# Reordering the work inside a tile of a gated delta-rule attention layer on eight cores

**Profiler page.** How to read it: one execution, slowest core, us unless ns; L and a number is a source line. 1 busy time by engine, 2 the same in 40 slices (tenths; PEclk the granted TensorE clock), 3 DMA queues, 4 the chain that set the end, 5 groups by cost and what they waited for, 6 DMA issues and landing times.

```text
span 3391.9 us, 81100 instructions; the slowest of 8 cores (3382.3 to 3391.9 us)
## 1 busy us (share of the span) xinstructions
PE 2764.6 (82%) x31852; PEld 1678.9 (49%) x31946; DVE 1829.0 (54%) x2939; ACT 1402.7 (41%) x1746; POOL 730.4 (22%) x761
## 2 busy tenths in 40 slices
PE   4888888888888888875003479999999999999998
PEld 3565656655655655554003444444444444444444
DVE  2266666666666666666008954445545445545453
ACT  2544444544445544432354533333333333333332
POOL 2344444455444454443000000000000000000000
PEclk8999999999999989976555679999999999999999
DMA  8111111111111111001799800000000000000000
GB/s 121 28 38 44 37 39 46 44 44 43 39 38 46 44 45 41 26 27 40 245 332 313 296 30 26 26 26 26 19 26 25 19 26 26 26 26 25 26 26 19
DMA packets 131936, 206.73 MB, mean 61 GB/s; under 512 B 88528, under 2 KB 88528, under 8 KB 129520
## 3 DMA queue, kind: packets, MB, share of 16 engines
q1 hardware_dynamic: 122304, 184.68, 16.9%
q0 software_dynamic: 9264, 16.85, 3.4%
HBM read 167.95 MB, written 33.55 MB: 59 GB/s over the span
## 4 chain that ended last, share of the span: by engine, by line
PE 66%; DVE 12%; issue 9%; DMA 5%; ACT 3%; POOL 3%; SPq 1%; DVEq 0%; POOLq 0%; ACTq 0%
PE Fp L1039 13%; PE Fp L1057 13%; PE Fp L1046 13%; PE Gp L697 7%; PE Fp L859 3%; PE Gp L723 3%; DVE wtn L1317 3%; PE Gp L712 2%; DVE Ut L1156 2%; PE Gp L825 2%; PE Fp L866 2%; DVE wlo L1312 2%; PE Gp L1027 2%; PE Gp L763 2%; DMA wst<-wg 2%
## 5 line engine op out<-in xcount | busy, mean ns | idle before, releaser
L1039 PE MATMUL Fp<-wg,xqfm 128*128 128x512 fp8e4 x2048 | 485.5, 380 | 1.3 <-ACT xqfm L1589 1.3
L1046 PE MATMUL Fp<-wu,xqfm 128*128 128x512 fp8e4 x2048 | 484.6, 379 | 0.0
L1057 PE MATMUL Fp<-wd,hqfm 128*128 128x512 fp8e4 x2048 | 447.2, 379 | 0.0
L1604 ACT ACTIVATE sil<-Fp,xsc 128x512 f32<-128x512 f32 x256 | 175.8, 687 | 561.3 <-PE Fp L1039 561.3
L666 POOL TENSOR_TENSOR lnv<-lnv,mhalf 128x1 f32<-128x1 f32 x32 | 17.5, 548 | 1741.7 <-DVE lnv L1387 1741.7
L1347 DVE SCALAR_TENSOR_TENSOR h<-Fp,xsc,sil 128x512 f32<-128x512 f32 x256 | 192.1, 750 | 371.4 <-PE Fp L1046 368.6
L697 PE MATMUL Gp<-xfm,wqkvT 128*128 128x256 bf16 x2048 | 284.0, 299 | 64.9 <-ACT qkvs L1450 63.1
L1046 PEld LDWEIGHTS Fp<-wu,xqfm 128*128 128x128 bf16 x2048 | 200.7, 98 | 242.5 <-issue 1.6
L1057 PEld LDWEIGHTS Fp<-wd,hqfm 128*128 128x128 bf16 x2048 | 200.4, 98 | 241.4
L1039 PEld LDWEIGHTS Fp<-wg,xqfm 128*128 128x128 bf16 x2048 | 194.1, 98 | 207.3 <-issue 3.2
L697 PEld LDWEIGHTS Gp<-xfm,wqkvT 128*128 128x128 bf16 x2048 | 208.8, 106 | 111.2 <-issue 68.5
(11 more groups left out here) (209 smaller groups left out, 4506.5 us busy)
## 6 DMA issues: line engine op xcount, KB each, us to landing
wst<-wg SPq DMA_DIRECT2D x16, 2048.0 KB, 13.9
wst<-wu SPq DMA_DIRECT2D x16, 2048.0 KB, 12.3
wst<-wd SPq DMA_DIRECT2D x16, 2048.0 KB, 12.0
x1t<-x SPq DMA_DIRECT2D x32, 512.0 KB, 3.6
x1s<-x1t SPq DMA_DIRECT2D x32, 512.0 KB, 2.7
x1g<-x1s SPq DMA_DIRECT2D x32, 512.0 KB, 3.3
out<-ot SPq DMA_DIRECT2D x32, 512.0 KB, 2.6
xbst<-x POOLq DMA_DIRECT2D x32, 256.0 KB, 4.1
```

The costliest lines, as they stand in the source:

```text
L1039: r = e.matmul(psg, lhsT=xqfm[:, xb + ic * 128: xb + (ic + 1) * 128], rhs=wg8[:, ic * INNER + cc * 512: ic * INNER + (cc + 1) * 512], star ...
L1046: r = e.matmul(psu, lhsT=xqfm[:, xb + ic * 128: xb + (ic + 1) * 128], rhs=wu8[:, ic * INNER + cc * 512: ic * INNER + (cc + 1) * 512], star ...
L1057: r = e.matmul(psolA if oc == 0 else psolB, lhsT=hqfm[:, kk * 128:(kk + 1) * 128], rhs=wd8[:, kk * 1024 + oc * 512: kk * 1024 + (oc + 1) * ...
L1604: e.activation(out=sil[:, (cc % 2) * 512:(cc % 2) * 512 + 512], in_=psg, func=AF.Silu, scale=xsc[:, 4 + 2 * (t % 2):5 + 2 * (t % 2)]).then ...
```

**Timings so far.**

| what | value |
|---|---|
| time, median of 3 runs (lowest to highest) | 3390.39 us (3388.74 to 3391.92) |
| the profiled execution: its own time; span of the slowest core | 3393.39 us; 3391.9 us |
| TensorE busy in 300 to 1300 us (attention phase) | 832.57 us of 1000, granted clock 0.93 |
| VectorE, ScalarE, GpSimd busy there | 641.06, 484.52, 467.03 us |
| TensorE busy in 1900 to 3391 us (feed-forward) | 1436.14 us of 1491 |
| one LayerNorm scaling on ScalarE (L1525), one square (L1500) | 1238 ns, 1051 ns |
| one activation table load on ScalarE | 1283 ns |

**Reference program.**

```python
# x: [8, 4096, 1024]; per sequence:
mixed = silu(causal_conv4(x @ W_qkv.T))            # 512 q, 512 k, 1024 v channels
z     = x @ W_z.T
beta  = sigmoid(x @ W_b.T);  g = -exp(A_log) * softplus(x @ W_a.T + dt_bias)
def step(S, inp):                                  # 16 heads of 64x64 state, over 4096 tokens
    S = S * exp(g_t);  delta = (v_t - S @ k_t) * b_t
    S = S + outer(k_t, delta);  return S, S @ q_t
o  = scan(step, 0, ...)
h_ = o * silu(z);  h_ = h_ * rsqrt(mean(h_*h_) + eps) * norm_weight
x  = layernorm(x + h_.reshape(...) @ W_out.T)
x  = layernorm(x + bitlinear_ffn(x))               # ternary weights, 8-bit activations, 1024 -> 4096 -> 1024
```

**Patch.** No operation is added or left out; the order changes on four engines, and one copy (`st`, 128x96) goes from VectorE to ScalarE.

- ScalarE: the square (`a_sq`) and the LayerNorm scaling (`a_ln`) of older tiles go behind the copy of the first convolution unit; the square behind the `kvk` copy, the scaling behind the second `qkv` copy. The copy of `st` is now done here, ahead of the last convolution copy.
- GpSimd: the decay triangles (`pool_tri`) and the first solve term (`pool_y0`) go from the end of the slot to its middle.
- VectorE: `meansq` one half round later, `hn` after `ba`; the scaling of the QS product (`v_t1`) before the second `OUT` sum and the second state sum; the `bn_stats` after the state sums.
- TensorE: `OUT` half 0 ahead of KU 0 and of `NT`.

```diff
     def unit_order(t):
...
-               ("conv", t, 2), ("z", t + 3, 1), ("qkv", t, 3), ("NT", t + 1, 0), ("OUT", t - 1, 0), ("OUT", t - 1, 1),
+               ("conv", t, 2), ("z", t + 3, 1), ("qkv", t, 3), ("OUT", t - 1, 0), ("NT", t + 1, 0), ("OUT", t - 1, 1),
...
     def pool_slot(e, t):
...
-        if has_stexp(t):
-            g = (t + 1) // 2
-            e.wait_ge(s_bb, g + 1)
-            e.wait_ge(s_ex, g + 1)
-            e.tensor_tensor(out=wb[:, (g % 2) * 32:(g % 2) * 32 + 32], in0=EX[:, (g % 2) * 96 + 32:(g % 2) * 96 + 64],
-                            in1=beta[:, (g % 2) * 32:(g % 2) * 32 + 32], op=ALU.mult).then_inc(s_wb, 1)
         if has_tile(t):
             wait_emptied(e, ("kvk", t, 0))
...
+        if has_stexp(t):
+            g = (t + 1) // 2
...
         pool_halo(e, t, 1)
+        if not has_ba(t):
+            pool_tri(e, t + 2)
+        pool_halo(e, t, 2)
+        pool_y0(e, t + 1)
         if has_ba(t):
...
+            e.wait_ge(s_bb, g + 1)
+            e.drain()
+            pool_tri(e, t + 2)
-        pool_halo(e, t, 2)
...
         pool_halo(e, t, 3)
-        pool_y0(e, t + 1)
-        tau = t + 2
...
+    def pool_tri(e, tau):
+        if not has_tile(tau):
+            return
+        if tau >= 1:
+            wait_filled(e, ("E", tau - 1, 1))
+            e.wait_ge(s_eb, 2 * tau)
...
     # pe_slot
         pe_PS(e, t, 0)
+        u_OUT(e, t - 1, 0)
+        pe_KU(e, t, 0)
         u_NT(e, t + 1)
-        pe_KU(e, t, 0)
-        u_OUT(e, t - 1, 0)
         pe_PS(e, t, 1)
...
     # v_slot
+        v_round(e, t, 3, 0)
         v_meansq(e, t - 1)
-        v_round(e, t, 3, 0)
         v_round(e, t, 3, 1)
-        v_hn(e, t - 1)
         v_round(e, t, 4, 0)
         v_ba(e, t)
+        v_hn(e, t - 1)
         v_round(e, t, 4, 1)
...
+        v_W(e, t, 0)
         v_beta(e, t)
-        v_W(e, t, 0)
         v_W(e, t, 1)
         v_U(e, t, 0)
+        v_OUT(e, t - 1, 0)
         v_S(e, t, 0)
-        v_OUT(e, t - 1, 0)
+        v_bn(e, t - 1, 0)
         v_U(e, t, 1)
+        v_t1(e, t)
         v_OUT(e, t - 1, 1)
+        v_S(e, t, 1)
+        v_bn(e, t - 1, 1)
         v_stats(e, t - 1)
-        v_t1(e, t)
-        v_S(e, t, 1)
-        v_st(e, t)
         v_O(e, t)
...
     # s_slot
         a_round(e, t, 2, 1)
-        a_ln(e, t - 2)
-        a_sq(e, t - 1)
         a_conv(e, t, 0)
         a_round(e, t, 3, 0)
         a_kvk(e, t + 1)
+        a_sq(e, t - 1)
         a_round(e, t, 3, 1)
         a_qkv(e, t, 1)
+        a_ln(e, t - 2)
         a_round(e, t, 4, 0)
...
         a_NT(e, t + 1)
+        a_st(e, t)
         a_conv(e, t, 3)
```

More of the change, by code:

```diff
@@ L612, in pool_slot @@
                                 in1=btri[:, h * 512:(h + 1) * 512], op=ALU.mult).then_inc(s_eb, 1)
+        if has_stexp(t):
+            g = (t + 1) // 2
+            e.wait_ge(s_bb, g + 1)
+            e.wait_ge(s_ex, g + 1)
+            e.tensor_tensor(out=wb[:, (g % 2) * 32:(g % 2) * 32 + 32], in0=EX[:, (g % 2) * 96 + 32:(g % 2) * 96 + 64],
+                            in1=beta[:, (g % 2) * 32:(g % 2) * 32 + 32], op=ALU.mult).then_inc(s_wb, 1)
         pool_halo(e, t, 0)
@@ L644, in pool_slot @@
         pool_halo(e, t, 3)
-        pool_y0(e, t + 1)
-        tau = t + 2
[L647 to L656, removed]
+    def pool_tri(e, tau):
[4 more added lines that the diff above has]
+            e.wait_ge(s_eb, 2 * tau)
+        e.tensor_tensor(out=heads(btri[:], 16), in0=bc_heads(tt16(beta, tau, 0, 32)), in1=bc_tri(tri[:]),
+                        op=ALU.mult)
+        e.tensor_tensor(out=heads(gtri[:], 16), in0=bc_heads(tt16(gv, tau, 0, 32)), in1=bc_tri(tri[:]),
+                        op=ALU.mult).then_inc(s_gt, 1)
     def pool_phase1(e):
@@ L1207, in v_OUT, with v_bn @@
         e.tensor_tensor(out=xt, in0=gbank(u), in1=xt, op=ALU.add).then_inc(emptied(u), 1)
+    def v_bn(e, p, oc2):
+        u = ("OUT", p, oc2)
+        if u not in unit_at:
+            return
+        xt = x1t[:, (p % 2) * 1024 + oc2 * 512:(p % 2) * 1024 + (oc2 + 1) * 512]
         wait_emptied(e, u)
@@ L1231, in v_ba @@
                         scalar2=87.0, op0=ALU.mult, op1=ALU.min).then_inc(emptied(u), 1)
[L1233 to L1240, removed]
     def v_beta(e, t):
@@ L1508, in a_ba, with a_st @@
         e.activation(out=bL[:], in_=bE[:, 0:32], func=AF.Ln, bias=onecol[:, 0:1]).then_inc(s_bl, 1)
+    def a_st(e, t):
+        u = ("st", t, 0)
+        if u not in unit_at:
+            return
+        wait_filled(e, u)
+        e.activation(out=EXr[:], in_=gbank(u)[:, 0:96], func=AF.Identity).then_inc(emptied(u), 1)
     def a_stexp(e, t):
```

**Effect.** New time over old: 0.9564, so faster.

The kernel now takes 3240.42 us (median of 4 runs, 3239.25 to 3262.76) against 3391.15 us before: a ratio of 0.9564, 95% interval 0.9531 to 0.9596, 151 us less. The profiled execution is the longest of the four (3262.76 us, span 3261.2 us). Its attention phase is like that of its other cores; its feed-forward matmuls took 385 ns against 380 ns in the kernel before, which is the likely reason why it is longer.

The account below looks back on a forecast made before the run. It took TensorE as busiest in attention, with three waits worth 9.7 us per pair, about 6 handed back through SyncE's fixed order; about 4 stay, 16 x 4 = 64, so 3390 - 64 = 3326 us, range 3245 to 3385.

Parts of the forecast that it names:

- the three waits: TensorE, attention: second projection 2.1 us every tile, kvv transposes 2.9 and decay matrix 2.6 every second; 155 us over 16 pairs.
- The step that failed: End of tile: output projection waits about 3 us for later hn transposes, handing back roughly 6 us of 9.7 per pair.
- the 5.12 us between store and load: SyncE: x load waits 5.1 us for the x1 store to land; store near 845.4, load near 850.5, transposes about 850.8.
- the time is nearer 3240 us if the transposes come early enough: Attention phase: if the hn transposes come early enough, the kernel takes nearer 3240 us.
- The rival named for slower: Late transposes delay the state chain 6 us per tile, 12 against 9.7 per pair; near 3427 us; chance of slower 0.13.

**Why the prediction was wrong.**

The time, 3240 us, lies below the range of 3245 to 3385 and far from the 3326 us named. The direction was right, and the three waits were real; the price set against them was wrong, and a second gain was missing.

**What made the kernel faster, from 3391.15 to 3240.42 us.** Two regroupings: GpSimd builds the triangles and the first solve term in the middle of its slot, and ScalarE copies the convolution before the square and the scaling, with the small `st` copy on ScalarE and the square's followers later. With these alone, the new end of the tile (OUT first, QS scaling early, bn_stats late) put back, the kernel took 3238.57 us; beside the other two that end is worth nothing. GpSimd's move alone brought 44 us (3349.30), the ScalarE group alone 62 us (3331.08); together they bring 152, some 47 more than the sum. The rest is hidden work: in the ScalarE group alone, tiles are shorter and the decay matrix then waits for GpSimd's triangles in every tile (57.5 us over 23 waits) where before it did in every second (28.1 over 11). With one part alone, a wait that the other removes stays or grows.

**The three waits, 9.7 us per pair of tiles.** Read rightly as far as they go. The wait of the second projection for the convolution copy fell from 2.1 to 0.4 us a tile, and that of the decay matrix for the triangles is gone; the kvv transposes no longer wait 2.9 us for the `st` copy, but 0.9 us for a convolution copy. TensorE's idle time as a whole fell by 2.8 us per tile on core 1, 5.7 per pair and not 9.7, since new waits of 1.4 us per pair (solve) and 0.7 us per tile (state) came up. Of the three, the move of the `st` copy was worth least: with the copy back on VectorE, in the new order, the kernel took 3252.23 us, 12 us more, with overlapping intervals.

**The step that failed: the output projection "will wait about 3 us" for the late transposes of `hn`, 6 us per pair handed back.** The order of events was right: store, load, transposes, output projection (OUT), and these transposes did become the longest item (15.4%) of the chain of waits. The size was not: the output projection waits 0.5 us a tile (13.2 us in 25 tiles). Two things were missed.

First, the forecast took the 5.12 us between store and load from one tile, and that tile was the worst of 21. SyncE's wait for the store, 300 to 1300 us, first before (3.0 us each), then after (2.4 us each):

```profile
SPq L449 <- DMA x1s<-x1t: 63.6, 21, 4.7
```

```profile
SPq L449 <- DMA x1s<-x1t: 59.5, 25, 2.8
```

In the kernel after, the transposes left 3.8 to 3.9 us behind the store in all 25 tiles, where the forecast had 5.4 (845.4 to 850.8): 1.5 of the 3 us were never there. Second, in every second tile TensorE waits 1.4 us for VectorE ahead of the solve, and so comes later to the output projection. In the odd tile read it was 1.48 us: from the end of the second projection's copy to PS went 16.7 us (844.47 to 861.19), against 15.2 before (845.78 to 860.98). There the transposes were waited for 0.7 us, as the output projection started 1.3 us behind their last issue and the forecast had left 0.7 us for that. With GpSimd's old slot and the rest of the change, where the solve does not wait, the transposes cost 1.6 us a tile (33.7 us in 21 waits), half of the 3 us.

**What was left out: the clock.** TensorE's granted clock in the phase rose from 0.93 to 0.99, and the same matmuls of a tile took 35.8 us instead of 37.9: 2.0 us x 31 tiles = 63 us of the 151 us by which the phase grew shorter on that core, as much as the whole forecast. The other 88 us are idle time; they alone would have given about 3303 us (an estimate, 3391 - 88), inside the range. The prediction also said that the time is nearer 3240 us if the transposes come early enough. That is the time measured, but by luck: it stands for all 155 us of the three waits, of which the idle time gave 88 and the clock, which the prediction did not have, 63. In the kernel before, a wait was mostly paid twice: in itself, and in what ran behind it. Of the 21 second projections that followed the wait for the convolution copy in 300 to 1300 us, 16 took 2.4 to 3.6 us and not 1.92; in the kernel after, no projection took more than 2.0 us in that stretch. Three stretches of the kernel before, with the granted clock behind the busy times:

```profile
883.00:886.57 3.57, 1.30 (x47) 1.08 (x41) 2.16 (x2) 3.54 (x6) 3.57 (x4) 0.98 0.39 150
886.57:890.07 3.50, 3.50 (x18) 2.24 (x20) 2.97 (x5) 1.04 (x3) 3.46 (x3) 0.53 0.39 90
890.07:894.00 3.93, 3.87 (x89) 2.70 (x91) 2.62 (x5) 1.79 (x3) 0.76 (x3) 1.00 0.20 69
```

TensorE was idle for 2.3 us up to 886.57, waiting for the convolution copy, after another 2.55 us up to 877.58 for the triangles; then the projection ran at 0.53, nearly all of it at the lower of the two levels, 1.2 of 2.4 GHz, and took 3.50 us, where the next one took 1.92. The Trainium skill, "TensorE: Matmul & The Clock Gate", section "What's actually happening", says the same: the throttled state is the default, activity releases it, and there are two levels; this trace agrees with its 0.53 behind an idle stretch and 1.00 behind a busy one.

**The rival named for slower** (late transposes delaying the state chain by 6 us a tile, 3427 us) came near in time, by another path, without GpSimd's move: with its old slot and the rest of the change the kernel took 3442.20 us, 51 us slower than before. With the new end of the tile VectorE's LayerNorm statistics come 2.5 us later relative to the next tile, and GpSimd's queue, which holds the first solve term and both triangles behind them, passes that on to every tile (91.4 us of waits for the triangles, `gtri`, in 21 tiles). So the harm was possible, but for the most part by GpSimd's queue: SyncE's late transposes cost 1.6 us a tile there, not 6. With the old end of the tile beside GpSimd's old slot the kernel took 3331.08 us; of the 3.6 us by which the new end makes that kernel's tile longer, the wait for `gtri` is 1.9 and that for the transposes 1.2. The new end also reorders OUT and the QS scaling, and the statistics alone were not tried.

**What to carry to other kernels.**

Price a wait from its total over many tiles and not from the one tile on the screen; the tile read here was the longest of 21. Ask too which other wait may come up ahead of it and cover it. Where TensorE idles in every tile, read the granted clock of the stretch behind the wait as well: here 2.8 us less idle time per tile came with another 2.0 us in faster matmuls. Work that waits for nothing late must not stand in a queue behind work that does: here 6 us of triangles and first solve term stood behind one 0.55 us operation that waited for statistics, and a reorder on other engines that is neutral without this lost 111 us with it, about half of that through this queue (1.9 of 3.6 us a tile).

**What the runs showed of the hardware that had not been expected.**

In eight kernels with the same operations, TensorE's busy time per tile mostly grew with its idle time: 35.8 us busy at 4.2 idle (clock 0.99), 36.2 at 5.2 (0.97), 37.1 at 6.5 (0.96), 37.9 at 7.0 (0.93). Two stand outside: 36.3 us at 3.5 idle (0.99) and 37.4 at 8.6 (0.93), so the sum of the idle time alone doesn't set it; what else does was not tried.

The load behind the x1 store left 4.3 to 5.1 us after it in three tiles in a row of the kernel before, and 2.7 to 3.2 us in the three tiles of the same part of the kernel after, with the same bytes. Over 300 to 1300 us it left 4.3 to 5.1 us after it in 7 of 21 tiles before, 2.7 to 3.1 us in the other 14, and never more than 3.2 us in 25 tiles after. No run looked for the reason; it stays open.
